# A graph network of two layers: h1 of the first batch turned by TensorE, eight end slots for turned weights, and the bias added by GpSimd

**Trace summary.** The page is one execution under the profiler, slowest core; times in us unless marked ns, Lnnn a source line. Parts: engine busy times, 40 slices in busy tenths (PEclk is TensorE's granted clock), DMA queues, the critical chain, the costliest instruction groups (busy, mean ns, idle before and its releaser), DMA issues.

```text
span 517.6 us, 11638 instructions
## 1 busy us (share of the span) xinstructions
PE 457.5 (88%) x4032; PEld 402.3 (78%) x4032; DVE 402.7 (78%) x841; ACT 410.2 (79%) x671; POOL 340.8 (66%) x296
## 2 busy tenths in 40 slices
PE   0389969968999999999899999999999999985395
PEld 0278948847888888887788888888888888874284
DVE  3797437988697879887688979887988688787982
ACT  2744647879898988898788999898989868888863
POOL 2733421696869865986389586977698548855585
PEclk9999989989999999999899999999999999999598
DMA  8911290389949995699569994899588764776594
GB/s 279 325 35 21 46 181 1 71 163 192 160 69 182 194 176 105 147 196 179 96 90 177 209 172 62 173 214 161 91 172 131 118 147 93 144 135 126 106 176 124
DMA packets 221897, 72.99 MB, mean 141 GB/s; under 512 B 203664, under 2 KB 220688, under 8 KB 221840
## 3 DMA queue, kind: packets, MB, share of 16 engines
q1 hardware_dynamic: 220864, 71.33, 71.1%
q10 hardware_dynamic: 976, 0.92, 0.6%
HBM read 13.50 MB, written 8.39 MB: 42 GB/s over the span
## 4 chain that ended last, share of the span: by engine, by line
PE 74%; DVE 9%; ACT 6%; POOL 5%; issue 3%; DMA 2%; POOLq 0%; SPq 0%; ACTq 0%; DVEq 0%
PE mix_ps L892 13%; PE mix_ps L894 13%; PE mix_ps L893 13%; PE tr_ps L975 8%; PE tr_ps L979 8%; PE tr_ps L976 8%; PE hw_ps L892 3%; PE hw_ps L894 3%; PE hw_ps L893 3%; DMA adj_rows<-in_adj 2%; DVE score L1198 2%; PE tr_ps L964 2%; POOL score L443 1%; DVE elu_neg L1224 1%; DVE score L1203 1%
## 5 line engine op out<-in xcount | busy, mean ns | idle before, releaser
L443 POOL TENSOR_TENSOR score<-score,p_hi 128x1024 f16<-128x1024 f32 x64 | 143.5, 2243 | 63.5 <-ACT p_hi L659 63.3
L893 PE MATMUL mix_ps<-g_lo,adjT_hi 128*128 128x256 f16 x512 | 139.6, 273 | 0.0
L892 PE MATMUL mix_ps<-g_hi,adjT_hi 128*128 128x256 f16 x512 | 139.6, 273 | 0.0
L894 PE MATMUL mix_ps<-g_hi,adjT_lo 128*128 128x256 f16 x512 | 139.6, 273 | 0.0
L975 PE MATMUL tr_ps<-g_hi,pT_hi 128*128 128x256 f16 x512 | 117.6, 276 | 13.8 <-DVE g_lo L1188 10.8
L976 PE MATMUL tr_ps<-g_lo,pT_hi 128*128 128x256 f16 x512 | 117.5, 276 | 0.0
L1203 DVE CUSTOM_DVE_ANT_0 score<-score,adj_rows 128x1024 f32<-128x1024 f32 x64 | 99.8, 1560 | 1.0 <-DVE score L1198 0.7
L1198 DVE SCALAR_TENSOR_TENSOR score<-tr_ps,s_col,score 128x1024 f32<-128x1024 f32 x64 | 81.1, 1277 | 11.9 <-ACT score L644 11.7
L649 ACT ACTIVATE score<-score,neg_max 128x1024 f32<-128x1024 f32 x64 | 73.2, 1144 | 12.1 <-DVE neg_max L1206 11.0
L659 ACT ACTIVATE p_hi<-score 128x1024 f16<-128x1024 f32 x64 | 66.8, 1051 | 18.3 <-DVE score L1213 18.3
L644 ACT ACTIVATE score<-s_rows,s_col 128x1024 f32<-128x1024 f32 x64 | 71.6, 1140 | 3.6 <-issue 1.5
(11 more groups left out here) (92 smaller groups left out, 886.0 us busy)
## 6 DMA issues: line engine op xcount, KB each, us to landing
xin<-in_x SPq DMA_DIRECT2D x8, 1024.0 KB, 6.0
out_x<-xmid SPq DMA_DIRECT2D x32, 256.0 KB, 2.4
adj_rows<-in_adj SPq DMA_DIRECT2D x4, 1024.0 KB, 14.4
pT_hi<-p_hi SPq DMA_TRANSPOSE x64, 3.3
pT_lo<-score SPq DMA_TRANSPOSE x64, 3.3
pT_hi<-in_L_gnn_weight ACTq DMA_DIRECT2D x1, 256.0 KB, 5.2
pT_hi<-in_L_gnn_W ACTq DMA_DIRECT2D x1, 256.0 KB, 9.1
pT_hi<-in_L_gnn_a ACTq DMA_DIRECT2D x1, 256.0 KB, 11.1
```

Of the source, the lines that this page charges most:

```text
L443: pool.tensor_tensor(score[:, r, 0:N // 2].bitcast(F16), score[:, r], p_hi[:, t % 2], ALU.subtract).then_inc(p_split, 1)
L892: pe.matmul(dst, left[0], right[0], start=first, stop=False)
L893: pe.matmul(dst, left[0], right[1], start=False, stop=False)
L894: return pe.matmul(dst, left[1], right[0], start=False, stop=last)
```

**Timings so far.**

- time, median of 3 (range): 521.39 us (520.5 to 522.49)
- the profiled execution: 519.41 us, span 517.6 us
- TensorE matmul busy: 457.5 us, 88%, 4032 matmuls
- TensorE weight load busy: 402.3 us, 78%
- VectorE (DVE) busy: 402.7 us, 78%
- ScalarE (ACT) busy: 410.2 us, 79%
- GpSimd (POOL) busy: 340.8 us, 66%
- mean granted TensorE clock: 0.973 of full speed
- chain that ended last: PE 74%, DVE 9%, ACT 6%, POOL 5%, issue 3%, DMA 2%
- HBM: 13.50 MB read, 8.39 MB written

**Task.**

```python
def gnn(x, adj, weight, bias):                  # layer 0
    deg = adj.sum(axis=1)
    d = jnp.where(deg > 0, jax.lax.rsqrt(deg), 0.0)
    norm_adj = adj * d[:, None] * d[None, :]
    support = jnp.einsum('bni,io->bno', x, weight)
    return jnp.einsum('nm,bmo->bno', norm_adj, support) + bias

def gat(x, W, a, beta, mask):                   # layer 1
    h = jnp.einsum('bnc,cf->bnf', x, W)
    s1 = jnp.einsum('bnf,f->bn', h, a[:F, 0]); s2 = jnp.einsum('bnf,f->bn', h, a[F:, 0])
    e = jax.nn.leaky_relu(s1[:, :, None] + s2[:, None, :], negative_slope=0.2)
    att = jax.nn.softmax(e * mask[None], axis=2)
    return jax.nn.elu(jnp.einsum('bij,bjf->bif', att, h) + beta * h)

h = jnp.maximum(layernorm(x), 0.0);  x = x + gnn(h, adj, w0, bias)
h = jnp.maximum(layernorm(x), 0.0);  x = x + gat(h, w1, a, beta, adj)
```

**Patch.** Three parts, and with them all the ordered lists of all engines are new.

1. For batch 0 h1 is not split and turned by DMA: TensorE turns the f32 tiles into `mix_ps` (first half) and `hw_ps` (second half), ACT takes the high and DVE the low part from there. x of batch 0 is loaded in two halves; the small weights are loaded by the queue of SyncE behind the adjacency.
2. Batches 6 and 7 use eight slots for the turned weights p in place of four; the other four lie in h1T, h1_f32, h1_hi and h1_lo, which are no longer in use then.
3. The bias: one matmul per row tile that started the accumulation in `mix` is gone; GpSimd adds bias - 1 to x in place, after relu_1 has read it and before `x1_stats_2` does.

```diff
-            sp.dma_start(xin[:, 0], x_rows[0]).then_inc(x_loaded[0], 16)
+            sp.dma_start(xin[:, 0, 0:TK], x_rows[0][:, 0:TK]).then_inc(x_first, 16)
+            sp.dma_start(xin[:, 0, TK:NT], x_rows[0][:, TK:NT]).then_inc(x_loaded[0], 16)
...
+        spare_hi = [part[:, i * NT:(i + 1) * NT] for part in (h1T_hi, h1T_lo) for i in range(2)]
+        def slot_of(s, t):
+            return t if s >= B - 2 else t % RING
+        def slot_hi(r):
+            return pT_hi[:, r] if r < RING else spare_hi[r - RING]
...
             def turn_p_hi(b, s, q, t):
-                r = t % RING
-                wait_first(sp, att_done, NT * b + t + 1 - RING)
+                r = slot_of(s, t)
+                if s == B - 1:
+                    sp.wait_ge(att_done, NT * (B - 2) + t + 1)
+                elif r < RING:
+                    wait_first(sp, att_done, NT * b + t + 1 - RING)
+                else:
+                    sp.wait_ge(g0_done, PAIRS * B)
                 wait_first(sp, p_hi_made, NT * b + t + 1)
-                sp.dma_start_transpose(pT_hi[:, r], p_hi[:, t % 2]).then_inc(pT_hi_landed[r], 16)
+                sp.dma_start_transpose(slot_hi(r), p_hi[:, t % 2]).then_inc(pT_hi_landed[r], 16)
...
+            def add_bias(bb, s, q, j):
+                if s == 0 and j == 0:
+                    pool.wait_ge(bias_ready, 1)
+                pool.wait_ge(h1_made, NT * bb + 2 * j + 2)
+                rows = xin[:, s % 2, 2 * j:2 * j + 2]
+                pool.tensor_tensor(rows, rows, bias_less[:].broadcast_to([P, 2, C]), ALU.add).then_inc(bias_added, 1)
...
+            def hi_h1T(bb, s, q, k):
+                act.wait_ge(h1_turned, k + 1)
+                act.activation(h1T_hi[:, halves(k)].rearrange("p j i -> p (j i)"), first_bank(k), ACT.Copy).then_inc(h1T_hi_made, 1)
...
+            def turn_h1(bb, s, q, k):
+                if k == 0:
+                    pe.wait_ge(consts, 3)
+                for i in range(TK):
+                    pe.wait_ge(h1_made, TK * k + i + 1)
+                    for c in range(CT):
+                        mm = pe.transpose(first_bank(k)[:, (i * CT + c) * P:(i * CT + c + 1) * P],
+                                          h1_rows(s, k)[:, i, c * P:(c + 1) * P], ident[:])
+                mm.then_inc(h1_turned, 1)
...
                 for i in range(2):
                     rows = slice((2 * j + i) * P, (2 * j + i + 1) * P)
-                    pe.matmul(mix_ps[:, j % 2, i * C:(i + 1) * C], bias_sum[:], bias_parts[:], start=True, stop=False)
                     for m in range(NT):
...
                         mm = product(mix_ps[:, j % 2, i * C:(i + 1) * C], (adjT_hi[:, m, rows], adjT_lo[:, m, rows]),
-                                     (g0_hi[:, m], g0_lo[:, m]), False, m == NT - 1)
+                                     (g0_hi[:, m], g0_lo[:, m]), m == 0, m == NT - 1)
...
+            def lo_h1T(bb, s, q, k):
+                dve.wait_ge(h1T_hi_made, k + 1)
+                dve.tensor_tensor(h1T_lo[:, halves(k)].rearrange("p j i -> p (j i)"), first_bank(k),
+                                  h1T_hi[:, halves(k)].rearrange("p j i -> p (j i)"), ALU.subtract).then_inc(h1T_split, 1)
...
             def x1_stats_2(bb, s, q, j):
...
+                dve.wait_ge(bias_added, PAIRS * bb + j + 1)
                 dve.wait_ge(mix_done, PAIRS * bb + j + 1)
```

TensorE's list in the loop and at the end, as one example of the new orders:

```diff
             def run(b, s, q):
+                project_1(b, s, q, 7)
+                project_0(b + 1, s + 1, q, 3)
                 spread_s2(b, s, q)
-                project_0(b + 1, s + 1, q, 3)
-                attend(b - 1, s - 1, q, 5)
                 mix(b + 1, s + 1, q, 0)
                 mix(b + 1, s + 1, q, 1)
+                attend(b - 1, s - 1, q, 5)
                 attend(b - 1, s - 1, q, 6)
                 attend(b - 1, s - 1, q, 7)
                 mix(b + 1, s + 1, q, 2)
                 mix(b + 1, s + 1, q, 3)
+                project_0(b + 2, s + 2, q, 0)
                 attend(b, s, q, 0)
...
+            attend(5, 5, 0, 5)
             mix(7, 7, 0, 0)
-            mix(7, 7, 0, 1)
-            attend(5, 5, 0, 5)
             attend(5, 5, 0, 6)
             attend(5, 5, 0, 7)
+            mix(7, 7, 0, 1)
             mix(7, 7, 0, 2)
+            attend(6, 6, 0, 0)
             mix(7, 7, 0, 3)
+            attend(6, 6, 0, 1)
+            attend(6, 6, 0, 2)
+            attend(6, 6, 0, 3)
             project_1(7, 7, 0, 0)
```

More of the change, by code:

```diff
@@ L112, in two_layers @@
         bias_rows = s2_rows[:, 0:C]
-        bias_less = s2_rows[:, C:2 * C]
         deg_junk = pT_lo[:].rearrange("p r j i -> p r (j i)")
         adj_scaled = score
+        spare_hi = [part[:, i * NT:(i + 1) * NT] for part in (h1T_hi, h1T_lo) for i in range(2)]
+        spare_lo = [h1_f32[:].bitcast(F16).rearrange("p t c -> p (t c)").rearrange("p (u j i) -> p u j i", u=2, j=NT)[:, i] for i in range(2)]
+        spare_lo += [part[:].rearrange("p t c -> p (t c)").rearrange("p (j i) -> p j i", j=NT) for part in (h1_hi, h1_lo)]
         hw_ps = ctx.enter_context(nc.psum_tensor("hw_ps", [P, 2, HALF], F32))
@@ L147, in two_layers @@
             sem, ("relu_made", "leaky", "masked", "neg_max_made", "exp_made", "beta_ready", "p_made", "p_hi_made", "p_split"))
-        pT_hi_landed = [sem(f"pT_hi_landed_{r}") for r in range(RING)]
-        pT_lo_landed = [sem(f"pT_lo_landed_{r}") for r in range(RING)]
+        pT_hi_landed = [sem(f"pT_hi_landed_{r}") for r in range(2 * RING)]
+        pT_lo_landed = [sem(f"pT_lo_landed_{r}") for r in range(2 * RING)]
         att_done, inv_made = map(sem, ("att_done", "inv_made"))
@@ L173, in of, with slot_lo, landings, wait_landed @@
             return rows[bass.ds(batch, 1)].rearrange("o p t c -> p (o t) c")
-        def landings(b, t):
-            return (b * (NT // RING) + t // RING + 1) * 16
+        def slot_of(s, t):
+            return t if s >= B - 2 else t % RING
+        def slot_hi(r):
+            return pT_hi[:, r] if r < RING else spare_hi[r - RING]
+        def slot_lo(r):
+            return pT_lo[:, r] if r < RING else spare_lo[r - RING]
+        def landings(b, s, t):
+            if s < B - 2:
+                return (b * (NT // RING) + t // RING + 1) * 16
+            return ((B - 2) * (NT // RING) * (t < RING) + b - (B - 2) + 1) * 16
+        def wait_landed(eng, landed, b, s, t):
+            if t < 0:
+                b, s, t = b - 1, s - 1, t + NT
+            if s >= 0:
+                eng.wait_ge(landed[slot_of(s, t)], landings(b, s, t))
         def g0_bank(s, j):
             return hw_ps[:, j - 2] if s == 0 and j >= 2 else mix_ps[:, j % 2]
+        def first_bank(k):
+            return (mix_ps, hw_ps)[k][:].rearrange("p b h -> p (b h)")
         def halves(k):
             return slice(k * TK * CT, (k + 1) * TK * CT)
-        def h1_stage(s, k):
-            return (h2_f32, h2_hi, h2_lo) if s == 0 and k == 1 else (h1_f32, h1_hi, h1_lo)
+        def h1_rows(s, k):
+            return h2_f32 if s == 0 and k == 1 else h1_f32
         def batches(eng, run):
@@ L205, in _ @@
                              adj_tiles[:, cut * CUT:(cut + 1) * CUT]).then_inc(adj_loaded[cut], 16)
+            sp.dma_start(w1_raw, w1.rearrange("(k p) c -> p k c", p=P)).then_inc(small_loaded, 16)
+            sp.dma_start(a_rows, a.rearrange("(i c) o -> o i c", i=2).broadcast_to([P, 2, C])).then_inc(small_loaded, 16)
+            sp.dma_start(bias_rows, bias.rearrange("(o c) -> o c", o=1).broadcast_to([P, C])).then_inc(small_loaded, 16)
+            sp.dma_start(beta_col[:], beta.rearrange("(o c) -> o c", o=1).broadcast_to([P, 1])).then_inc(small_loaded, 16)
             sp.dma_start(xin[:, 1], x_rows[1]).then_inc(x_loaded[1], 16)
@@ L280, in run @@
                 turn_p_lo(b, s, q, 3)
[L282 to L285, removed]
+                turn_p_hi(b, s, q, 4)
+                turn_h1_hi(b + 2, s + 2, q, 1)
+                turn_h2_hi(b + 1, s + 1, q, 1)
+                turn_p_lo(b, s, q, 4)
+                turn_h2_lo(b + 1, s + 1, q, 1)
+                turn_h1_lo(b + 2, s + 2, q, 1)
+                store(b, s, q, 0)
             turn_h1_hi(1, 1, 0, 0)
@@ L363, in _ @@
             turn_p_lo(7, 7, 0, 7)
+            store(6, 6, 0, 3)
             store(7, 7, 0, 0)
@@ L417, in split_1 @@
             def split_1(bb, s, q, k):
[L418 to L424, removed]
+                wait(pool, h1T_lo_landed[1 - k], 16 * (bb - 1 + k))
+                pool.wait_ge(h1_hi_made, NK * (bb - 1) + k + 1)
+                pool.tensor_tensor(h1_lo[:], h1_f32[:], h1_hi[:], ALU.subtract).then_inc(h1_split, 1)
+            def add_bias(bb, s, q, j):
[4 more added lines that the diff above has]
+                pool.tensor_tensor(rows, rows, bias_less[:].broadcast_to([P, 2, C]), ALU.add).then_inc(bias_added, 1)
             def split_2(bb, s, q, k):
-                if s == 0 and k == 0:
-                    pool.wait_ge(h1T_lo_landed[1], 16)
                 wait(pool, h2T_lo_landed[1 - k], 16 * (bb + k))
@@ L494, in _ @@
```

(160 more changed lines are left out.)

535 lines of the change are left out of this document (248 added, 287 removed).

**Estimate beforehand.** TensorE was taken to set the pace between 155 and 414 us and the softmax to bound the end. 521.4 - 6.5 (matmuls) + 1 (stalls) - 3.5 (opening) - 3.5 (end) = 508.9 us; predicted 509, range 500 to 517.

**Outcome.** The kernel now needs 3.8% more time.

| | before | after |
|---|---|---|
| time, median (range), 4 runs each on the same chip | 520.94 us (520.24 to 522.49) | 540.75 us (539.25 to 541.78) |
| ratio, 95% interval | | 1.0381 (1.0351 to 1.0411) |
| span of the profiled execution | 517.6 us | 537.4 us |
| TensorE / DVE / ACT / GpSimd busy, us | 457.5 / 402.7 / 410.2 / 340.8 | 461.7 / 424.4 / 410.5 / 395.5 |

What follows compares the result with a forecast made beforehand.

Steps and rivals of the forecast that it cites:

- 1 us of stalls: Mixing of the batches: GpSimd's 32 bias additions, 47 us in all, would cause only small stalls, 1 us added.
- The busy share: GpSimd per batch: about 41 us busy plus 4 x 1.48 makes 47 of the new 53.2 us, 88%.
- that is below TensorE, so small stalls: Batches: GpSimd at 88% stays below TensorE, and bias is needed only when mixing is done, so 1 us.
- The matmuls: Nearly all inside TensorE's saturated stretches: removing 64 bias matmuls of 0.109 us saves 7.0 us, taken as 6.5.
- The opening: Start of mixing: turned h1, less GpSimd and queue work, and earlier degrees and first splits save 3.5 us.
- The end: From 466 to 492 us, softmax-bound: eight slots and an earlier low part of the last g1 tile save 3.5 us.
- The prediction's rival: GpSimd late with low parts, TensorE waiting 3 us in six batches, opening gives nothing: about 528 us; slower overall 0.09.
- all ways to a slower kernel: Whole kernel: chance of the change making it slower, given as 0.09, against faster 0.86 and within half a per cent 0.05.

**Why the prediction was wrong.**

**The main cause is GpSimd's list.** I had put the 32 additions of the bias at 1 us of stalls, because GpSimd would be 88% busy, below TensorE, and the bias is needed only when the mixing is done. They cost 27 us: with the additions and their wait taken out of the changed kernel it took 513.8 us in place of 540.75 (the spans of the profiled executions differ by 24.5 us), and with this part alone in the kernel before it took 538.57 us in place of 520.88. The busy share was foreseen nearly right (47 of 53.2 us per batch forecast, a batch being timed from one copy of the spread s2 to the next; 49.9 of 57.6 measured, 43.4 of 53.4 without the additions). The step that failed is "that is below TensorE, so small stalls". GpSimd works through its list in order; between the additions stand the low parts of p, the last additions behind ELU, the factors of the layer norm and the low parts of h1 and h2. Some of the work did go into gaps, but only about half: in the whole kernel GpSimd was busy for 51.9 us more, its idle time fell by 27.4 us (169.3 to 141.9), and the span grew by 24.5. The additions took up 5.3 us more per batch in that list, and the batches 1 to 5 became 3.4 to 5.8 us longer. That it is the time taken up, and neither the signals nor the data, is shown by two runs: with additions of 128x4 elements, 0.2 us each, the same waits and signals gave 514.93 us; with a power of 128x6 elements, 1.37 us each, the same places gave 539.05 us.

On TensorE the 24.5 us are 18.6 us more of standing idle (75.7 in place of 57.1 us) and 5.9 us more for the same 3984 matmuls (461.7 us busy in place of 455.8). The second part is read as the clock, a cost for which the prediction had no term. Behind a wait of 2.2 us that ended at 160.99 us, the granted clock from 161 to 165 us was 0.57 of full speed, mostly the lower of the two levels (1.2 in place of 2.4 GHz), and 22 matmuls ran in these 4 us; from 402 to 406 us, at a clock of 1.00, 38 did. It did not fall behind every such wait: one of 2.6 us, ended at 220.16 us, was followed by 1.00.

**Much of the way from GpSimd to TensorE leads through longer instructions on DVE.** Between the kernel without additions and the changed one, DVE's busy time rose from 401.6 to 424.4 us and GpSimd's from 343.6 to 395.5, 9.7 us more than the additions' 42.2. The sum of ELU on DVE takes 0.69 us at the median; 15 of the 32 were longer than 0.84 us in the changed kernel, and 3 without the additions. Timelines show one such case in batch 1 (start, length, engine, line, instruction), DVE and then GpSimd in the changed kernel

```profile
148.66 2.44 DVE L1283 SCALAR_TENSOR_TENSOR elu_neg<-elu_neg,elu_pos 128x512 f32<-128x512 f32 x1
```

```profile
148.41 2.14 POOL L454 TENSOR_TENSOR h_lo<-h_f,h_hi 128x1024 f16<-128x1024 f32 x1
```

and the same sum without the additions:

```profile
147.87 0.68 DVE L1266 SCALAR_TENSOR_TENSOR elu_neg<-elu_neg,elu_pos 128x512 f32<-128x512 f32 x1
```

GpSimd's low part of h1 ends at 148.41 + 2.14 = 150.55 us, and 0.55 us later DVE's sum is done too, at 151.10. Without the additions that low part started at 145.37 us and was over when the sum began. All 15 long sums ended 0.53 to 0.55 us after a GpSimd instruction that was running when they began: a low part or a last addition, in no case an addition of the bias. DVE instructions that have one of their inputs in PSUM (leaky relu, 1250 to 1286 ns; x1, 661 to 692 ns) show no such case among 64 and 32. The Trainium skill, in SBUF — State Buffer, section "Who interferes with whom", says that a DVE instruction with two SBUF inputs contends with a GpSimd instruction that reads SBUF and that the one that issued later blocks until the first has ended; these rows agree.

A second long sum follows at 154.18 us (1.72 us). So x1, the output of the first layer that DVE makes from the mixed tile, starts 3.6 us later than without the additions, where this batch began at the same time within 0.1 us; 2.8 of the 3.6 us come from these two sums, and TensorE, which needs the tile's place in PSUM, waits for it. DVE in the changed kernel and without the additions, and TensorE in the changed kernel with its idle time in brackets:

```profile
160.17 0.68 DVE L1233 SCALAR_TENSOR_TENSOR xmid<-mix_ps,xin 128x512 f32<-128x512 f32 x1
```

```profile
156.59 0.68 DVE L1216 SCALAR_TENSOR_TENSOR xmid<-mix_ps,xin 128x512 f32<-128x512 f32 x1
```

```profile
160.99 0.27 PE L935 MATMUL mix_ps<-w_hi,h1T_hi 128*128 128x256 f16 x1 [2.17 <-DVE xmid L1233]
```

Each of TensorE's five waits for x1 stands behind two such long sums; together they are 11.2 of the 18.6 us by which its idle time grew, and without the additions there is none. Not every long instruction belongs to the loss: the mask with maximum of 3.15 us that starts at 155.82 us takes 3.16 us at the same place without the additions. What share of the 27 us this blocking makes stays open, for no run held GpSimd's list full and kept DVE's instructions short. In the old order the additions cost about as much with no wait of TensorE for x1 at all, so the way differs with the order; what it leads through there was not found.

**The matmuls were costed right.** Forecast 6.5 us for the 64 bias matmuls at 0.109 us each; putting them back into the changed kernel without additions cost 8.4 us by the medians, 7.2 by the spans, and a batch went from 53.4 to 54.26 us.

**The opening won more than forecast, and it was given back.** I took 3.5 us for turning h1 on TensorE and the new order at the start; with the new orders and the bias still on TensorE, batch 0 is ready for its softmax 5.2 us earlier (ACT copies its s2 at 78.3 against 83.5 us) and batch 2 still 5.8 us earlier. Then the batch over the turn of the loop takes 65.9 us in place of 57.2, and all is lost: from there on that kernel is 0.5 to 2.9 us behind. At the turn TensorE stands still for 6.7 us with nothing to wait for in the profile, and for 1.8 us more a little later; the old order had 2.0 and 0.4. The prediction had no term for the loop's turn.

**The end won nothing.** I took 3.5 us for eight slots and an earlier low part of the last g1 tile. From the last copy of s2 to the end the kernel before takes 52.5 us and the changed one 52.5, without additions 52.5 and with the bias matmul back 52.6. The 10.8 us wait for the low part is gone, but TensorE waits in its place for turned p (4.0 + 3.7 + 3.0 + 1.2 us). The batch ahead of that stretch, from the copy of s2 in batch 6 to that in batch 7, even took 54.1 us with the new orders and the bias on TensorE, where it took 52.3 before. The unchanged 52.5 us fit a stretch bounded by the softmax, as the prediction itself had it, in which a wait taken from TensorE is worth nothing. The eight slots were not timed alone.

**The sum as measured:** 520.9 us before; +1.3 for opening, slots and orders together (522.16 with the bias matmul kept); -8.4 for the matmuls (513.8); +27 for the additions (540.75). The prediction's rival, that GpSimd hands its low parts over late and TensorE waits 3 us in each of six batches, came nearer, but all ways to a slower kernel had 9%; its "about 528 us" adds up to 529.4 from its own terms (521.4 - 6.5 + 18 - 3.5). The batches 1 to 5 are 3.4 to 5.8 us longer than without the additions. Of its mechanism the traces show GpSimd late, but TensorE's new waits are mostly for DVE (11.2 us for x1, 6.0 us more for low parts of g1), and hardly for low parts that GpSimd makes (turned low parts of p: 3.0 us, 0.8 without the additions). The opening's gain was real but spent elsewhere.

**What to carry to other kernels.**

A busy share of an in-order engine says how much it does, not how much it can take: moving eight matmuls (0.87 us per batch) off a saturated TensorE onto a GpSimd that was busy for 81% of a batch without them made the batches 3.4 to 5.8 us longer than they are without the additions. Before work is moved, look at what stands behind it in the receiving engine's list, how long the engine waits before the next of those instructions (only that gap is free), and what another engine will be doing when they start later. And a kernel that was changed in three parts should be timed in parts: here one part lost 27 us, one won 8, and the rest, with its many new orders, came to +1.3.

**What the runs showed of the hardware that was not expected.**

- A GpSimd power of 128x6 f32 elements takes 1.35 us (median) and one of 128x4 1.04 us, as much as an addition of 128x512 (1.27 us). Small GpSimd instructions are not small in time when they are powers.
- At the turn of the loop TensorE pauses without a cause that the profile shows. It stood for 2.0 us in the kernel before, 6.9 us in the changed one, 3.4 us in the changed one with the load of x issued some 8 us earlier (233.4 us in place of 241.8). In the five kernels with the new orders in which the load was issued 2 to 3 us ahead of the pause it lasted 6.4 to 7.0 us; in the two with the old orders, with the load nearly 18 us ahead, 1.9 and 2.0 us. The load under way may be the reason for half of the long pause; moving it halved the pause, but moved other transfers against the loop's turn too. The Trainium skill, in Runtime: NRT & Kernel Launch, section "Instruction fetch mechanics", says that a taken branch whose target is not in the current window forces a DMA fetch before execution goes on; the pauses stand where such a fetch would. The profile lists packets of two instruction queues in these microseconds (in the changed kernel one between 243.8 and 246 us and one between 246 and 248, inside the pause), but no row here says that TensorE waited for them.
- GpSimd's power for the second layer norm (128x4) went from 1065 to 1631 ns on average when its list was fuller: being held up works in both directions. The one that starts at 151.28 us takes 2.12 us and ends 0.9 us after DVE's mask with maximum (151.29, 1.21 us); all ten long ones end 0.9 us after such a mask.
